# A two-layer kernel on eight cores: the first layer's eviction moves from VectorE to ScalarE and GpSimd

**Trace summary.** How to read it: one execution, slowest core, us unless ns; L and a number is a source line. 1 busy time by engine, 2 the same in 40 slices (tenths; PEclk the granted TensorE clock), 3 DMA queues, 4 the chain that set the end, 5 groups by cost and what they waited for, 6 DMA issues and landing times.

```text
span 259.9 us, 9339 instructions; the slowest of 8 cores (251.7 to 259.9 us)
## 1 busy us (share of the span) xinstructions
PE 224.7 (86%) x4138; PEld 185.3 (71%) x4138; DVE 166.4 (64%) x380; ACT 95.2 (37%) x219; POOL 45.3 (17%) x63
## 2 busy tenths in 40 slices
PE   3648479689996897964959999999999999999995
PEld 3644475587994897964858575658568888888884
DVE  3873985959999999872835984474765694232202
ACT  3625256396445572632103118070247301012000
POOL 1005600032221402110000001600005920007000
PEclk9999777899999999985668999999999999999999
DMA  7999999987632320329989453280200001001011
GB/s 174 301 301 339 285 274 326 316 289 204 164 64 82 92 55 5 67 38 198 135 245 229 173 126 124 59 289 9 63 3 3 3 3 43 3 0 43 0 40 42
DMA packets 19016, 33.83 MB, mean 130 GB/s; under 512 B 1920, under 2 KB 14480, under 8 KB 18848
## 3 DMA queue, kind: packets, MB, share of 16 engines
q1 hardware_dynamic: 12160, 24.49, 32.2%
q10 hardware_dynamic: 6816, 8.75, 13.6%
HBM read 31.06 MB, written 2.17 MB: 128 GB/s over the span
## 4 chain that ended last, share of the span: by engine, by line
PE 56%; DVE 18%; DMA 11%; DVEq 7%; issue 5%; SPq 1%; ACT 1%; POOL 0%; ACTq 0%; POOLq 0%
PE ps L743 18%; PE ps L900 17%; PE ps L865 12%; DMA xin<-in_x 6%; PE ps L830 5%; DVE ps L996 5%; DMA lo_direct<-in_lo 4%; DVE onehot L978 3%; DVEq L995 2%; PE ps L876 2%; DVE x1t L1223 1%; DVE y_sb L1261 1%; PE ps L776 1%; DVE lo_direct L960 1%; DVE front L938 1%
## 5 line engine op out<-in xcount | busy, mean ns | idle before, releaser
L743 PEld LDWEIGHTS ps<-bd,onehot 128*128 128x128 fp8e4 x3072 | 82.7, 98 | 25.8 <-issue 18.0
L743 PE MATMUL ps<-bd,onehot 128*128 128x36 bf16 x3072 | 86.0, 181 | 16.9 <-issue 7.1
L996 DVE COPY_PREDICATED ps<-hi_words,ps 128x384 f32<-128x384 uint8 (+1 forms) x132 | 50.7, 387 | 37.1 <-PE ps L743 29.7
L579 ACT ACTIVATE w<-ps 128x96 f32<-128x96 f32 (+1 forms) x88 | 16.9, 244 | 113.8 <-DVE ps L996 113.5
L900 PE MATMUL ps<-xc,w_hi 128*128 128x512 f32 (+1 forms) x144 | 42.6, 373 | 0.0
L830 PE MATMUL ps<-ht,q_t 128*128 128x256 f32 x256 | 38.0, 308 | 3.0 <-issue 1.6
L830 PEld LDWEIGHTS ps<-ht,q_t 128*128 128x128 f32 x256 | 35.3, 212 | 4.4 <-ACT q_t L546 1.8
L865 PE MATMUL ps<-strips,x1m 128*32 128x512 f32 (+3 forms) x336 | 32.4, 487 | 0.0
L447 POOL TENSOR_TENSOR w_lo<-w,w_hi 128x1024 fp32r<-128x1024 f32 x8 | 19.2, 2431 | 72.9 <-ACT w_hi L605 72.9
L900 PEld LDWEIGHTS ps<-xc,w_hi 128*128 128x128 f32 x144 | 26.1, 189 | 4.4 <-issue 0.2
L900 PE MATMUL ps<-xc,w_lo 128*128 128x512 f32 (+1 forms) x72 | 26.3, 366 | 0.0
(11 more groups left out here) (127 smaller groups left out, 198.6 us busy)
## 6 DMA issues: line engine op xcount, KB each, us to landing
strips<-kpad SPq DMA_DIRECT2D x14, 512.0 KB, 7.7
xin<-in_x SPq DMA_DIRECT2D x8, 512.0 KB, 16.3
w<-in_x SPq DMA_DIRECT2D x8, 512.0 KB, 10.2
q_raw<-in_q SPq DMA_DIRECT2D x4, 768.0 KB, 14.7
lo_direct<-in_lo ACTq DMA_DIRECT2D x2, 960.0 KB, 12.1
lo_words<-in_lo_top ACTq DMA_DIRECT2D x8, 192.0 KB, 4.8
lo_words<-four_dram ACTq DMA_DIRECT2D x8, 192.0 KB, 5.2
hi_words<-in_hi ACTq DMA_DIRECT2D x10, 144.0 KB, 4.8
```

Source lines behind the costliest of these rows:

```text
L579: last = a.activation(w1[:, l, t:t + 2, s], view[:, :, :, leaf], ACT.Copy)
L743: last = mm(ps[:, 4 + 2 * u + i, k * GO * LW:(k + 1) * GO * LW], onehot[c % 2][:, k, t + i, :], bd[c % 2][:, part, k, :], start=(part == 0 ...
L996: last = v.copy_predicated(view[:, :, :, 0:w], masks[:, l].unsqueeze(3).to_broadcast([P, 2, k, w]), view[:, :, :, w:2 * w])
```

**Starting point.**

| what | value |
|---|---|
| time, median of 3 (lowest, highest) | 263.43 us (262.3, 277.24) |
| profiled execution's own span, slowest core (7) | 259.9 us |
| spans of the eight cores | 251.7 to 259.9 us |
| busy, share of the span: PE, DVE, ACT, POOL | 86%, 64%, 37%, 17% |
| first-layer tiles | 49.4 to 137.9 us |
| convolution | 141.7 to 194 us |
| second layer's matmuls | 198.5 to 256.7 us |

**Computes.**

```python
# x: (32, 64, 1024); W0: (1024, 1024) from 6-bit codes, scale and zero point
# first layer: a 64x64 mix of the channels, chosen per batch entry, then a quantized linear layer
h = einsum('bct,bcd->bdt', x, L0_cond_weights[condition])
x = x + einsum('bsk,nk->bsn', h, (codes - zero_point) * scale) + bias0
# second layer: causal convolution along t with a kernel per channel, masked to the length of the batch entry
mask = arange(1024) < length[:, None]
u = x * mask
y = irfft(rfft(u, 2048) * rfft(K, 2048))[..., :1024] + u * D
y = y * mask
# then a linear layer; rows with norm over 64 use 8-bit lookup weights, the others 4-bit ones
x = x + where(norm(y) > 64, y @ w8.T, y @ w4.T) + bias1
```

**Patch.** The convolution reads `x1t` itself; the masks `x1m` and their inputs are gone (the output of the convolution is still masked, and a causal convolution takes nothing from later steps). ScalarE evicts each first-layer tile, scaled and with the bias, into one of two `scaled` buffers. GpSimd multiplies the row sums by the zero-point factors and adds them to `x1t`, then adds `scaled`. TensorE waits for ScalarE's eviction. VectorE's copy that selects this core's half of `x1t` moves from before the convolution to after it. The lists of units and of what follows them are new: 17 in place of 18 stand behind tiles, 11 in the convolution as before, 8 in place of 7 in the last stage.

```diff
-UNITS_UP_TO_TILES = (2, 4, 1, 1, 0)
-UNITS_AFTER_TILE = (0, 0, 1, 0, 2, 1, 0, 1, 0, 2, 0, 2, 1, 5, 1, 2)
-UNITS_IN_CONV = ((1, 0, 2, 0), (1, 0, 1, 1), (0, 0, 2, 0), (0, 0, 1, 2))
-MASKS_AHEAD = (0, 0, 0, 0, 0, 0, 0, 1, 0, 0, 0, 1, 0, 0, 1, 0)
-MASKS_BEHIND = (0, 0, 0, 0, 0, 0, 0, 6, 1, 0, 0, 0, 1, 2, 0, 3)
-ANGLES = (2, 1)
-ROUNDED = ((5, 0), (5, 0), (5, 1))
-DAMPED = (6, 0)
-WEIGHTED = (10, 0)
+UNITS_UP_TO_TILES = (2, 1, 3, 2, 0)
+UNITS_AFTER_TILE = (0, 0, 0, 1, 2, 1, 0, 1, 1, 0, 1, 2, 1, 5, 1, 1)
+UNITS_IN_CONV = ((2, 1, 1, 0), (1, 0, 1, 1), (0, 0, 1, 0), (0, 0, 1, 2))
+ANGLES = (0, 0)
+ROUNDED = ((2, 0), (5, 1), (5, 1))
+DAMPED = (7, 1)
+WEIGHTED = (11, 0)
...
-LATE = (4, 9, 10)
-MATCH_BEHIND = (0, 0, 2, 2, 0, 0, 0, 0, 0, 2, 2)
-SPREAD_BEHIND = (0, 0, 4, 2, 0, 2, 4, 6, 0, 2, 2)
+LATE = (4, 5, 7, 9)
+MATCH_BEHIND = (0, 0, 2, 2, 0, 2, 2, 2, 0, 0, 4)
+SPREAD_BEHIND = (4, 0, 6, 2, 0, 4, 4, 6, 0, 2, 6)
...
-STORE_FOURS_AT = 2
+STORE_FOURS_AT = 3
...
-            def add(n):
-
+            def add_zero_points(n):
+
+                h, k = TILES[n]
                 if n in (0, 2, KT // 2):
                     pool.wait_ge(ld_xt[(0, 2, KT // 2).index(n)], 16)
-                pool.wait_ge(added_ok, n + 1)
-                g.tensor_tensor(rows_of(n), rows_of(n), added[n % 2][:], ALU.add).then_inc(xb_ok, 1)
+                if k == 0:
+                    pool.wait_ge(hsum_ok, h + 1)
+                if n == 0:
+                    pool.wait_ge(factors_ok, 1)
+                pool.drain()
+                g.tensor_scalar(zeros_part[:], hsum_bc[h][:], nzs[:, k:k + 1], None, ALU.mult)
+                pool.drain()
+                g.tensor_tensor(rows_of(n), rows_of(n), zeros_part[:], ALU.add)
+
+            def add_tile(n):
+
+                pool.wait_ge(scaled_ok, n + 1)
+                g.tensor_tensor(rows_of(n), rows_of(n), scaled[n % 2][:], ALU.add).then_inc(x1_ok, 1)
...
+            add_zero_points(0)
             for n in range(NT):
                 if n == NT // 2 - 1:
                     for j in range(2, QUADS):
                         diagonal(j)
-                if 1 <= n < NT - 1:
-                    add(n + 1)
+                if n + 1 < NT and n + 1 != NT // 2:
+                    add_zero_points(n + 1)
+                pool.drain()
+                add_tile(n)
+                if n + 1 == NT // 2:
+                    add_zero_points(n + 1)
...
-            def zero_points(n):
+            def scaled_tile(n):
 
                 h, k = TILES[n]
                 if n >= 2:
-                    act.wait_ge(xb_ok, n - 1)
-                a.activation(added[n % 2][:], hsum_bc[h][:], ACT.Identity, scale=nzs[:, k:k + 1],
-                             bias=bias0[:, k:k + 1]).then_inc(added_ok, 1)
-
-            bias0 = chan0[:, 2 * KT:3 * KT]
+                    act.wait_ge(x1_ok, n - 1)
+                act.wait_ge(ffn0, n + 1)
+                a.activation(scaled[n % 2][:].rearrange("p d b -> p b d"),
+                             ps[:, 2 + n % 2, 0:HR].rearrange("p (b d) -> p b d", d=D), ACT.Identity,
+                             scale=scale0[:, k:k + 1], bias=bias0[:, k:k + 1]).then_inc(scaled_ok, 1)
+
+            scale0, bias0 = chan0[:, 0:KT], chan0[:, 2 * KT:3 * KT]
...
-            act.wait_ge(masks_ok, 1)
-            zero_points(0)
-            zero_points(1)
...
             for n in range(NT):
+                scaled_tile(n)
...
-                    pe.wait_ge(x1_ok, n - 1)
+                    pe.wait_ge(scaled_ok, n - 1)
...
-                        pe.wait_ge(x1m_ok, KT + 1 + j)
+                        pe.wait_ge(x1_ok, KT + 1 + j)
...
-                                last = mm(banks(0)[32 * i:32 * i + 32, a:b], x1m[:, TOGETHER * q + i, j, :], blocks,
+                                last = mm(banks(0)[32 * i:32 * i + 32, a:b], x1t[:, j, (TOGETHER * q + i) * B:(TOGETHER * q + i + 1) * B], blocks,
...
-                tt(mask_in[:], tid[:].unsqueeze(2).to_broadcast([P, KT, B]),
-                   len_bc[:].unsqueeze(1).to_broadcast([P, KT, B]), ALU.is_lt)
...
                 ts(nzs[:], zero0, 32.0, -1.0, ALU.subtract, ALU.mult)
                 dve.drain()
-                tt(nzs[:], nzs[:], scale0, ALU.mult).then_inc(masks_ok, 1)
+                tt(nzs[:], nzs[:], scale0, ALU.mult).then_inc(factors_ok, 1)
...
-            def masked(m):
-
-                h, k = TILES[m]
-                x = x1t[:, k, :].rearrange("p (d b) -> p d b", b=B)[:, :, h * HB:(h + 1) * HB]
-                tt(x1m[:, :, k, h * HB:(h + 1) * HB], x,
-                   mask_in[:, k, h * HB:(h + 1) * HB].unsqueeze(1).to_broadcast([P, D, HB]), ALU.mult).then_inc(x1m_ok, 1)
...
-            for n, (h, k) in enumerate(TILES):
-
-                dve.wait_ge(xb_ok, n + 1)
-                dve.wait_ge(ffn0, n + 1)
-                x = x1t[:, k, :].rearrange("p (d b) -> p b d", b=B)[:, h * HB:(h + 1) * HB, :]
-                stt(x, ps[:, 2 + n % 2, 0:HR].rearrange("p (b d) -> p b d", d=D), scale0[:, k:k + 1], x,
-                    ALU.mult, ALU.add).then_inc(x1_ok, 1)
-                masks(MASKS_AHEAD[n])
+            for n in range(NT):
+
...
-                masks(MASKS_BEHIND[n])
...
-            lower, upper = (x1t[:, i * OT:(i + 1) * OT, :].rearrange("p k r -> p (k r)") for i in range(2))
-            v.copy_predicated(lower, half_sel[:].to_broadcast([P, OT * R]), upper)
...
+            lower, upper = (x1t[:, i * OT:(i + 1) * OT, :].rearrange("p k r -> p (k r)") for i in range(2))
+            v.copy_predicated(lower, half_sel[:].to_broadcast([P, OT * R]), upper)
```

More of the change, by code:

```diff
@@ L115, in program @@
                                ("cond_all", B, I32), ("set_no", 1, F32)])
[L116 to L120, removed]
+    const_all, (ident, ones, chan0, len_row, bias1, half_sel) = packed(
+        "const_all", r_const + 768, [("ident", P, F32), ("ones", P, F32), ("chan0", 3 * KT, F32),
+                                     ("len_row", 1, I32), ("bias1", OT, F32), ("half_sel", 1, I32)])
     len_f = const("len_f", [P, 1], F32)
@@ L162, in x_in @@
         return xin[i][:, half * 512:(half + 1) * 512]
-    x1m = nc.alloc_sbuf_tensor_at("x1m", [P, D, KT, B], F32, offset=r_x)
     yo = [nc.alloc_sbuf_tensor_at(f"yo{i}", [P, R], F32, offset=r_x + 2048 * i) for i in range(2)]
@@ L184, in program @@
     hsum_bc = [nc.alloc_sbuf_tensor_at(f"hsum_bc{i}", [P, D, HB], F32, offset=r_toep + 1024 * i) for i in range(2)]
-    added = [nc.alloc_sbuf_tensor_at(f"added{i}", [P, D, HB], F32, offset=r_toep + 2048 + 1024 * i) for i in range(2)]
+    scaled = [nc.alloc_sbuf_tensor_at(f"scaled{i}", [P, D, HB], F32, offset=r_toep + 2048 + 1024 * i) for i in range(2)]
     diag = nc.alloc_sbuf_tensor_at("diag", [P, R], F32, offset=r_toep + 6144)
+    zeros_part = nc.alloc_sbuf_tensor_at("zeros_part", [P, D, HB], F32, offset=r_const + 4608)
     mask8 = nc.alloc_sbuf_tensor_at("mask8", [P, R], I32, offset=used[0] - 8192 + 4096)
@@ L241, in program @@
     mix_mm, h_ev, ht_mm, ht_hi, ht_lo = (sem(n) for n in ("mix_mm", "h_ev", "ht_mm", "ht_hi", "ht_lo"))
-    diag_ok, hsum_mm, hsum_ok, xb_ok = (sem(n) for n in ("diag_ok", "hsum_mm", "hsum_ok", "xb_ok"))
-    ffn0, x1_ok, x1m_ok = sem("ffn0"), sem("x1_ok"), sem("x1m_ok")
+    diag_ok, hsum_mm, hsum_ok = (sem(n) for n in ("diag_ok", "hsum_mm", "hsum_ok"))
+    ffn0, scaled_ok, x1_ok, factors_ok = sem("ffn0"), sem("scaled_ok"), sem("x1_ok"), sem("factors_ok")
     conv_mm, y_ok, xt_mm, xh_ok, xl_ok = (sem(n) for n in ("conv_mm", "y_ok", "xt_mm", "xh_ok", "xl_ok"))
@@ L247, in program @@
     lut_hi, lut_ok, lut1_ok, bd_ok = sem("lut_hi"), sem("lut_ok"), sem("lut1_ok"), sem("bd_ok")
-    added_ok = sem("added_ok")
     oh_ok = sem("oh_ok")
@@ L251, in program @@
     whi_ok, wlo_ok = sem("whi_ok"), sem("wlo_ok")
-    main1, yo_ok, masks_ok = sem("main1"), sem("yo_ok"), sem("masks_ok")
+    main1, yo_ok = sem("main1"), sem("yo_ok")
     AFTER = dict(zip(("start", "mix0", "turn0", "mix1", "turn1"), UNITS_UP_TO_TILES))
@@ L430, in _ @@
                 diagonal(j)
-            add(0)
-            add(1)
+            add_zero_points(0)
             for n in range(NT):
@@ L685, in _ @@
                     convert(3)
-                if n + 2 < NT and n not in (NT // 2 - 1, NT // 2 - 2):
-                    zero_points(n + 2)
                 if n == 1:
@@ L691, in _ @@
                     sums_of_h(1)
-                    zero_points(n + 1)
-                    zero_points(n + 2)
                 if n == LOW_WORDS_AT[1]:
@@ L1131, in _ @@
             spread(0)
-            scale0, zero0, bias0 = (chan0[:, i * KT:(i + 1) * KT] for i in range(3))
+            scale0, zero0 = (chan0[:, i * KT:(i + 1) * KT] for i in range(2))
             def angles_of_waves():
@@ L1144, in angles_of_waves, with factors_of_zero_points @@
                 fraction(fr2[:], wdt[:], 0.5 / TAU, t1[:]).then_inc(angles_ok, 1)
-            def masks_and_zero_points():
+            def factors_of_zero_points():
                 dve.wait_ge(ld_const, 16)
```

(7 more changed lines are left out.)

**After the run.** The kernel now needs 1.6% more time.

| kernel | median us | lowest to highest | executions |
|---|---|---|---|
| before | 262.87 | 260.80 to 277.24 | 4 |
| changed | 266.44 | 264.83 to 277.79 | 4 |

The changed kernel took 1.0157 of the time of the kernel before, 95% interval 1.0083 to 1.0230: slower, by 4 us. The same kernel was measured again later, with twelve executions beside seventeen of the kernel before: 263.62 against 261.02 us, ratio 1.0089, interval 1.0053 to 1.0125. The second is the firmer number. In some executions several cores run at a lower clock and take longer, so ratios compare only executions free of that and can differ from the quotient of the medians, and as the first profiled execution of the changed kernel was such a one (four cores, up to 276.0 us), everything shown of it is from the second, whose slowest core is core 2 with 263.2 us.

The account below looks back on a forecast made before the run. The prediction took the first-layer tile stage as bounded by VectorE's chain of waits up to 114 us, with TensorE right behind. It summed 263.4 - 4.5 (idle) - 2 (clock) = 256.9 us, predicting 257, 8 in 10 between 252 and 263 us.

Parts of the forecast that it names:

- TensorE sits right behind VectorE, so an empty VectorE gives back only what TensorE idles.: First-layer tile stage: waits chain on VectorE up to 114 us, TensorE busy 14.3 and 14.4 of 15 us stretches.
- Of TensorE's 7.0 us of idle time I take 4.5 us back.: From 50 to 115 us: short waits for VectorE, or ScalarE behind it, sum to 7.0 us; 4.5 us comes back.
- Fewer waits keep the clock up, 2 us.: From 115 to 142 us, granted clock 0.63: 19.7 us busy would be some 16 at full clock; 2 us taken.
- pauses inside units while the strips load: From 115 to 142 us: 7.1 of 7.3 us TensorE idle is "issue", two pauses that nothing in the change removes.
- ScalarE's count stays.: Tile stage: each scaled eviction replaces a 592 ns zero-point product, though it now stands ahead of later matmuls.
- rival of 269 us by late evictions: ScalarE's queue evicts late, GpSimd holds the scaled buffers, 0.5 us a tile: 263.4 + 8 - 2 = 269 us; slower 0.10.
- GpSimd should keep up.: Tile stage: two more passes a tile; estimated 3.3 us a tile, sixteen making 52 us of a 92 us stage.
- The unit moved out of the stage is no gain.: A unit moved from the tile stage costs the same in the last stage, so nothing is credited.
- The half-select copy was free as forecast: The moved copy falls beside TensorE's last stage and is taken as free.

**Why the prediction was wrong.**

The prediction gave 257 us, 252 to 263, with 0.58 for faster by over 2%; the changed kernel took 266.44 us beside 262.87 us, and 263.62 beside 261.02 us when measured again (ratio 1.0089, 1.0053 to 1.0125).

**The main cause.** The kernel became slower because the new lists of where the decoding units and their helpers stand cost about 1%, and the relief of VectorE gave almost nothing to set against it. With the old lists put back into the changed kernel, all else as changed, it took 261.11 us beside 261.59 (0.9986, 0.9936 to 1.0037). The same lists on a kernel in which VectorE still evicts cost 2% (0.9947 without them, 1.0160 with them). Within the lists the loss is spread: the part up to tile 11 makes TensorE reach the kernel build (the matmuls that form the convolution's kernels, between two tiles) 1.4 us later for the same units, mostly by a lower granted clock at the start of the tiles; the part from tile 12 makes the last stage 60.3 us in place of 58.4 and gives back 1.5 us before the convolution; each part alone measured 1.002. The prediction never priced the lists: it treated the placement as neutral, a unit here or there. That step is missing from the sum, at 2.7 us (0.9986 to 1.0089). The larger part of the miss is the gain of 6.5 us that the sum did contain, 4.5 us of idle time and 2 us of clock: with the old lists back, the whole of the new eviction gained 0.4 us (0.9986), which can't be told from nothing.

**"TensorE sits right behind VectorE, so an empty VectorE gives back only what TensorE idles."** Right as far as tested. With the masks gone, the half-select copy moved and all else as before, VectorE's busy time from 50 to 104 us fell from 48.7 to 45.4 us in the mean of the cores, and the time to 0.9947 (259.32 against 261.59 us), some 1.4 us.

**"Of TensorE's 7.0 us of idle time I take 4.5 us back."** Wrong, and the largest term of the sum: none of it came back. TensorE's waits from the second half of tile 0 to the kernel build sum to 5.2 us in the kernel before and 6.0 us in the changed one, mean of eight cores. With the old lists in the changed kernel they are 5.2 us again. The prediction called them short waits for VectorE, or for ScalarE behind it, and credited them to a lighter VectorE; only 0.7 us (mean of eight cores) was a wait for its eviction, and ScalarE's eviction cost 1.1 us of waits in its place. 1.2 us was the wait for VectorE's split of h, which is gone, but a unit behind the transposes waits 1.1 us now. 1.5 us is the chain of mix, row sums and transposes, which the change doesn't touch, and it stayed to the hundredth. 1.7 us is the kernel build's wait for the wave products, which became 2.0 us: on core 0 those products stand in VectorE's queue behind a wait for code words (0.28 us before, 1.64 us changed) and seven one-hot instructions, which took 3.40 us in place of 1.98 us while GpSimd did its added passes. The wait for the products was 1.4 us with the old lists and 1.5 us with the new ones but without those passes.

**"Fewer waits keep the clock up, 2 us."** The 2 us did not come, and the waits did not get fewer, so the link itself was not put to the test there. The 0.63 from 115 to 142 us was the clock of one core, the slowest of that execution; the others had 0.84 to 0.94. The mean of the eight cores from 104 to 137 us was 0.867 before and 0.853 after. Where a wait did change, at the start of the tiles, it grew: TensorE waited 2.7 us in place of 1.4 ahead of the second half of tile 0, and the granted clock from 48 to 60 us was 0.81 in place of 0.88. That is the lists' doing and not the eviction's (1.0 us and 0.90 with the old lists back). The pauses inside units while the strips load, which the prediction rightly left where they were, went on (4.8 us between kernel build and convolution before and with the old lists, 5.9 us in the changed kernel).

**"ScalarE's count stays."** The count, not the length: an eviction from PSUM took 789 ns where the product it replaced took 592, 12.4 us in place of 9.0. It cost little: TensorE waited 1.1 us for these evictions where it had waited 0.7 us for VectorE's (means of eight cores), and eviction by ScalarE with the old lists (0.9986) can't be told from eviction by VectorE without masks (0.9947). The rival of 269 us by late evictions, with GpSimd holding the buffers for 0.5 us a tile (a size that no row shows), did not come about: ScalarE waited for GpSimd once, 1.1 us on most cores.

**"GpSimd should keep up."** Right: 2.8 us a tile against an estimate of 3.3, and no wait of TensorE ahead of the convolution ended with it. What was left out is its toll on VectorE. Without its two added passes the changed kernel measured 1.0067 (1.0028 to 1.0106), which is no clear difference from 1.0089.

**"The unit moved out of the stage is no gain."** Not quite: it costs 1.9 us in the last stage and gives back 1.2 to 1.5 us before the convolution, and the convolution took 0.5 to 1.3 us more. The half-select copy was free as forecast: the last stage is 58.4 us with it moved and 58.4 us before.

What stays open: how much above 1% the loss is (the two measurements, 1.0157 and 1.0089, have intervals that overlap), which single entry of the early lists costs its 1.4 us, and why the pauses inside units grew by 1 us (each ended shortly after a packet of instructions had landed). Single entries can't be tried by themselves: one unit put back behind the last tile opened a wait of 2.9 us for a chunk's weights in the convolution and made the kernel 1.0247 (1.0188 to 1.0305).

**What to carry to other kernels.**

Before crediting idle time of the bounding engine to an engine that gets lighter, name the releaser and the chain behind each wait: only a wait that ends with the work removed can come back, and another can take its place. When a diff also rewrites a hand-made schedule, price the schedule as a change of its own and test it apart from the mechanism; here the mechanism was worth a fraction of a per cent and the schedule lost 1%. Read stage times and clocks over all cores, as the slowest core of one execution has the worst luck of that execution.

**What the runs showed of the hardware that had not been expected.**

- A VectorE instruction slowed beside GpSimd: seven one-hot instructions of 128x768 uint16 took 3.40 us with GpSimd at work and 1.98 us with it idle, in one execution. On cores 3 and 7 it was 3.11 and 3.12 us against 1.97 and 1.98, and the kernel before had 1.97 to 1.98 us at the same place of the program on all three.
- TensorE paused inside runs of like matmuls without a wait for any engine (ahead of the last 87 and the last 47 matmuls of two units), 1.3 and 2.2 us in the kernel before and 3.3 and 4.9 us in the changed one on core 0, while the strips loaded. The trace's records of DMA packets point to what ended these pauses: the kernel before and the changed one have 38 of over 0.4 us between the kernel build and the last stage, on eight cores, and each ended 1.2 to 1.6 us after a 16 KB packet of an instruction queue had landed.

```profile
q8 instruction: 32, 0.52, 0.8%
```

  32 such packets for 4138 matmuls and as many weight loads make some 129 matmuls a packet, an estimate from these rows, and the first three places of these pauses (matmuls 1873, 2001 and 2129) stand 128 matmuls apart. So the instructions seem to have come late beside the strips; no run here moves the strips or the instructions to test it.
- Ahead of the second half of tile 0, a longer wait of TensorE went with a lower granted clock from 48 to 60 us in all eleven traces (means of eight cores): five have waits of 0.6 to 1.5 us and a clock of 0.88 to 0.94, six have 2.6 to 4.0 us and 0.75 to 0.81.
- With a wait of 2.85 us in the middle of the convolution, the granted clock was 0.83 in the ten microseconds around it and 1.00 in the ten before and behind; the unit behind the wait took 2.27 us where its like took 1.97.
